# A cross-attention and routed feed-forward kernel: the attention loop written out, and the chunk pipelines of the light branch reordered

### What is the reference?

```python
x = x + xattn(layernorm(x), ctx)          # x (4, 1024, 512), ctx (4, 2048, 512), 8 heads of 64, mask all true
y = layernorm(x)
# the feed-forward of y, float32 throughout:
light = ff(y, gamma_l, w1_l, b1_l, w2_l, b2_l)      # 512 -> 256 -> 512
s = y @ routing_token
scores = coor_descent(s, n_iters=50, k=576)         # 50 rounds, each a logsumexp over a batch's 1024 tokens
selected = top_k(scores, 512)                       # in each of the 4 batches
heavy = ff(y[selected], gamma_h, w1_h, b1_h, w2_h, b2_h)   # 512 -> 2048 -> 512
x = x + y_ff, where y_ff = light, and heavy is added at the selected tokens

def ff(x, gamma, w1, b1, w2, b2):
    h = rmsnorm(x, gamma)
    return gelu(h @ w1.T + b1) @ w2.T + b2
```

### What was edited?

- `attend`: on each of the five engines the hardware loop over the 8 passes becomes 8 passes written out one after the other.
- `project_out`: a chunk is split two chunks ahead (`split_hi(c + 2)` and `split_lo(c + 2)` in chunk c), and its load of the attention's output is issued four chunks ahead.
- `light_and_route`: the subtraction that makes the lo part of the hidden layer moves from VectorE to GpSimd; the hi and lo parts get two buffers, z gets two, the results four PSUM banks (the transposed rows keep two); TensorE's order in a chunk is `hidden(c)` and then `turn(c + 1)` and `result(c - 1)` by turns; the routing steps of VectorE are laid out anew; only the first batch is ranked there, and its rows are gathered into the first buffer of z; the weights of the heavy branch are loaded at other places, and its gamma and bias 1 are loaded here.
- `heavy`: the other three batches are ranked in its first stages (24 tiles, two in a stage, where it was 16), their rows of scores loaded one by one into two buffers; the tokens of batch 1 are scattered only after that batch is ranked.

```diff
--- before
+++ after
@@ -749,7 +749,7 @@
                                          skip_group_check=True)
                 last.then_inc(pv_done, 1)

-            with again(nc, pe, B * HALVES) as it:
+            for it in range(B * HALVES):
...
@@ -857,12 +857,15 @@
                          ).then_inc(rt_loaded, 16)
             load_o(1)
             load_x(1)
+            load_o(2)
+            load_o(3)
             sp.dma_start(w1_raw[:, :, :], rows_by_tile(w1, KT)).then_inc(w_loaded[1], 16)
             sp.dma_start(w2_raw[:, :, :], rows_by_tile(w2, ML)).then_inc(w_loaded[2], 16)
             for c in range(LCHUNKS):
                 if c + 2 < LCHUNKS:
-                    load_o(c + 2)
                     load_x(c + 2)
+                if c + 4 < LCHUNKS:
+                    load_o(c + 4)
                 store_z(c)
...
@@ -886,8 +889,8 @@
             split_hi(1)
             for c in range(LCHUNKS):
                 u = c % 2
-                if 1 <= c < LCHUNKS - 1:
-                    split_hi(c + 1)
+                if c + 2 < LCHUNKS:
+                    split_hi(c + 2)
...
-                if 1 <= c < LCHUNKS - 1:
-                    split_lo(c + 1)
+                if c + 2 < LCHUNKS:
+                    split_lo(c + 2)
...
-        g_hi, g_lo = sb("g_hi", [P, ML, CH], F32R), sb("g_lo", [P, ML, CH], F32R)
+        g_hi, g_lo = sb("g_hi", [P, 2, ML, CH], F32R), sb("g_lo", [P, 2, ML, CH], F32R)
...
+            def hidden_lo(c, m):
+                pool.wait_ge(g_is_hi, c * ML + m + 1)
+                if c >= 2:
+
+                    pool.wait_ge(y_done, (c - 1) * TILE)
+                pool.tensor_tensor(g_lo[:, c % 2, m, :], g[:, m, :], f32(g_hi[:, c % 2, m, :]),
+                                   ALU.subtract).then_inc(g_is_lo, 1)
+
+            for c in range(BASES + 2):
+                hidden_lo(c, 0)
+                if c == BASES - 1:
+                    pool.wait_ge(bias_made, 4)
+                    pool.wait_ge(row_out, 16)
+                    pool.dma_start(row[:, :], score_row[0:N].rearrange("(a n) -> a n", a=1).partition_broadcast(P)
+                                   ).then_inc(row_in, 16)
+                hidden_lo(c, 1)
...
             pool.wait_ge(placed, 1)
-            load_row(1)
             scatter_tokens(pool, ranks, slots, 0, scattered)
+            hidden_lo(LCHUNKS - 1, 0)
+            hidden_lo(LCHUNKS - 1, 1)
             pool.wait_ge(scattered, 16 * NT_B)
             pool.dma_start(slot[:, 0:ST, :], slots[0:CHOSEN, :].rearrange("(t p) a -> p t a", p=P)
                            ).then_inc(slot_loaded, 16)
+
+            pool.wait_ge(turned, (LCHUNKS - 1) * KT)
             pool.wait_ge(slot_loaded, 16)
             for t in range(ST):
-                pool.indirect_dma_start(out=z_heavy[:, t, :], out_offset=None, in_=z_rows,
+                pool.indirect_dma_start(out=z[:, 0, t, :], out_offset=None, in_=z_rows,
                                         in_offset=by_token(slot, t)).then_inc(z_first, 16)
             pool.wait_ge(z_first, 16 * ST)
...
             def load_z(c):
-                if c:
-
-                    sp.wait_ge(turned, c * KT)
-                sp.dma_start(z[:, :, :], rows_of(z_rows, c)).then_inc(z_loaded, 16)
+                if c >= 2:
+
+                    sp.wait_ge(turned, (c - 1) * KT)
+                sp.dma_start(z[:, c % 2], rows_of(z_rows, c)).then_inc(z_loaded[c % 2], 16)

             def load_w1(n):
+                if n == KT:
+
+                    sp.wait_ge(placed, 1)
                 to, k = (heavy_w1_hi, heavy_w1_lo)[n // KT], n % KT
                 sp.dma_start(f32(to[:, k, :]), w1_split[n // KT, :, k * FH:(k + 1) * FH]).then_inc(w1_arrived, 16)
...
             load_z(1)
+            sp.dma_start(heavy_gamma_col[:, :], gamma_h).then_inc(heavy_loaded, 16)
+            sp.dma_start(heavy_b1_col[:, :], b1_h).then_inc(heavy_loaded, 16)
             for c in range(LCHUNKS):
-                load_w1(c)
-                if c:
-
-                    sp.wait_ge(out_stored, 16 * c)
-                    sp.dma_start(f32(heavy_w2[:, c - 1].rearrange("p a m d -> p (a m d)")),
-                                 w2_split[:, c - 1].rearrange("p a m d -> p (a m d)")).then_inc(w2_arrived, 16)
+                if c < LCHUNKS - 1:
+                    load_w1(c if c < KT else c + 1)
                 if c + 2 < LCHUNKS:
                     load_z(c + 2)
-                sp.wait_ge(out_done, (c + 1) * TILE)
-                sp.dma_start(rows_of(out_rows, c), x1[:, c]).then_inc(out_stored, 16)
-            sp.wait_ge(out_stored, 16 * LCHUNKS)
-            sp.dma_start(f32(heavy_w2[:, LCHUNKS - 1].rearrange("p a m d -> p (a m d)")),
-                         w2_split[:, LCHUNKS - 1].rearrange("p a m d -> p (a m d)")).then_inc(w2_arrived, 16)
+                if c >= 3:
+                    load_w2(c - 3)
+                if c >= 2:
+                    store_out(c - 2)
+            load_w1(KT)
+            for c in range(LCHUNKS - 2, LCHUNKS):
+                load_w2(c - 1)
+                store_out(c)
+            load_w2(LCHUNKS - 1)
             sp.wait_ge(w1_arrived, 16 * 2 * KT)
+            sp.wait_ge(heavy_loaded, 32)
...
             for c in range(LCHUNKS):
-                i = c * SLOTS_PER_CHUNK
-                for m in range(ML):
-                    hidden(c, m)
-                    beside_slot(i + m)
-                for n in range(KT):
-                    if c + 1 < LCHUNKS:
-                        turned_hi(c + 1, n)
-                    beside_slot(i + ML + n)
-                for t in range(TILE):
-                    beside_slot(i + ML + KT + t)
+                hidden(c, 0)
+                turned_hi(c + 1, 0)
+                turned_hi(c + 1, 1)
+                if c < BASES:
+                    act.wait_ge(levelled, rounds_of(c)[-1] + 1)
+                    act.activation(lg[:, :], level[:, :], ACT.Ln, scale=float(2 ** LIFT)).then_inc(logged, 1)
+                turned_hi(c + 1, 2)
+                turned_hi(c + 1, 3)
+                if c + 1 < BASES:
+                    exponent(c + 1)
+                if c + 1 == BASES:
+                    act.wait_ge(chosen_cut, 1)
+                    act.activation(chosen[:, :], above[:, :], ACT.Exp).then_inc(chosen_done, 1)
+                    act.wait_ge(chosen_done, 1)
+                    act.dma_start(score_row.rearrange("(n p) -> n p", p=P), chosen[:, :]).then_inc(row_out, 16)
+                hidden(c, 1)
...
-            def hidden_lo(c, m):
-                dve.wait_ge(g_is_hi, c * ML + m + 1)
-                dve.tensor_tensor(g_lo[:, m, :], g[:, m, :], f32(g_hi[:, m, :]),
-                                  ALU.subtract).then_inc(g_is_lo, 1)
-
...
-                for b in range(2):
-                    dve.wait_ge(row_in[b], 16)
-                    for t in range(NT_B):
-                        done = rank_tile(dve, ranks, junk, row, b, t, counted, done)
-                        yield
-                    place_tokens(dve, ranks, b, counted, done, added, placed)
+                dve.wait_ge(row_in, 16)
+                for t in range(NT_B):
+                    done = rank_tile(dve, ranks, junk, row, 0, t, counted, done)
                     yield
-
-            route_steps = routing()
-
-            def beside_slot(i):
-                for step in beside[i]:
-                    next(route_steps)
-
-            next(route_steps)
+                place_tokens(dve, ranks, 0, counted, done, added, 0, placed)
+                yield
...
+            def before_turned(c):
+
+                if c < BASES:
+                    rounds = len(rounds_of(c))
+                    step(2)
+                    add_y(c - 2, 2)
+                    step(2)
+                    add_y(c - 2, 3)
+                    step(3)
+                    step(rounds - 7)
+                else:
+                    ranks_here = 2 if c == BASES + 1 else 0
+                    if c == BASES:
+                        step()
+                    add_y(c - 2, 2)
+                    step(ranks_here)
+                    add_y(c - 2, 3)
+                    step(ranks_here)
+
+            def after_turned(c):
+                if c < LCHUNKS:
+                    turned_lo(c + 1, 0)
+                    turned_lo(c + 1, 1)
+                add_y(c - 1, 0)
+                if c < BASES:
+                    step()
+                if c < LCHUNKS:
+                    turned_lo(c + 1, 2)
+                add_y(c - 1, 1)
+                if c < LCHUNKS:
+                    turned_lo(c + 1, 3)
+                if c == BASES:
+                    step(3)
+                if c == BASES + 1:
+                    step(2)
+
+            step()
             dve.wait_ge(b2_loaded, 32)
             dve.wait_ge(bias_made, 3)
             dve.tensor_tensor(bias_row[32:33, :], row[32:33, 0:D], f32(bias_row[32:33, :]),
@@ -1346,64 +1383,67 @@
             dve.wait_ge(small_loaded, 32)
```

(169 more changed lines are left out.)

128 lines of the change are left out of this document (47 added, 81 removed).

### What does the profiler show before the change?

One profiled execution on the slowest core, in us unless ns is written; L12 is line 12 of the kernel. 1 busy time (PEld: TensorE's weight loads), 2 busy tenths in 40 slices (PEclk: granted clock), 3 DMA queues, 4 the chain that ended last, 5 costly groups with the idle time before them and its releaser, 6 DMA issues. The chain is left out here.

```text
span 2817.3 us, 50194 instructions
## 1 busy us (share of the span) xinstructions
PE 2523.3 (90%) x15584; PEld 2225.8 (79%) x15584; DVE 2024.0 (72%) x3859; ACT 1769.0 (63%) x3173; POOL 547.4 (19%) x676
## 2 busy tenths in 40 slices
PE   2799999999999999999999999999946575799998
PEld 2689889988988998898899889889935454588886
DVE  5589779978978997897899789689934476442232
ACT  3478768867876886787788588678834441111110
POOL 0013203221320232132023113212200001121110
PEclk7899999999999999999999999999968787899999
DMA  8421222132121213212131222303155254401100
GB/s 316 159 74 47 50 76 95 39 105 75 51 64 59 95 40 103 77 49 87 38 96 43 96 83 48 112 9 102 38 186 175 99 194 158 146 16 45 45 31 15
DMA packets 143363, 242.06 MB, mean 86 GB/s; under 512 B 33122, under 2 KB 69506, under 8 KB 138372
## 3 DMA queue, kind: packets, MB, share of 16 engines
q1 hardware_dynamic: 128980, 202.05, 22.4%
q0 software_dynamic: 9280, 22.07, 2.8%
q10 hardware_dynamic: 4848, 14.70, 1.3%
HBM read 177.77 MB, written 61.00 MB: 85 GB/s over the span
## 5 line engine op out<-in xcount | busy, mean ns | idle before, releaser
L633 DVE TENSOR_TENSOR b_ptlo<-b_ps,b_pthi 128x512 fp32r<-128x512 f32 x1024 | 661.0, 686 | 74.4 <-ACT b_pthi L566 66.7
L566 ACT ACTIVATE b_pthi<-b_ps 128x512 fp32r<-128x512 f32 x1024 | 596.3, 598 | 144.6 <-PE b_ps L730 116.9
L730 PE MATMUL b_ps<-ident,b_probs 128*128 128x128 f32 x4096 | 592.9, 273 | 9.3 <-DVE b_ptlo L633 7.2
L745 PE MATMUL b_ps<-b_pthi,b_vs 128*128 128x256 f32 x2048 | 586.4, 312 | 5.4 <-DVE b_ptlo L633 5.4
L555 ACT ACTIVATE b_probs<-b_probs,b_lowest 128x1024 f32<-128x1024 f32 x512 | 584.9, 1143 | 9.7 <-DVE b_lowest L620 9.7
L745 PE MATMUL b_ps<-b_ptlo,b_vs 128*128 128x256 f32 x2048 | 520.8, 280 | 0.0
L730 PEld LDWEIGHTS b_ps<-ident,b_probs 128*128 128x128 f32 x4096 | 473.8, 140 | 49.7 <-DVE b_ptlo L633 15.4
L745 PEld LDWEIGHTS b_ps<-b_pthi,b_vs 128*128 128x128 f32 x2048 | 386.1, 189 | 14.8 <-DVE b_ptlo L633 8.7
L745 PEld LDWEIGHTS b_ps<-b_ptlo,b_vs 128*128 128x128 f32 x2048 | 388.2, 190 | 5.2
L620 DVE CUSTOM_DVE_ANT_0 b_probs<-b_ps,b_mask_add,b_lowest 128x1024 f32<-128x1024 f32 x256 | 327.6, 1280 | 38.0 <-DVE b_lowest L620 35.7
L710 PE MATMUL b_ps<-b_ks,b_qhi 128*128 128x512 f32 x1024 | 330.0, 403 | 8.6 <-DVE b_lowest L620 8.6
(11 more groups left out here) (179 smaller groups left out, 3633.0 us busy)
## 6 DMA issues: line engine op xcount, KB each, us to landing
raw<-ctxT SPq DMA_DIRECT2D x18, 1024.0 KB, 5.8
b_mask_in<-mask SPq DMA_DIRECT2D x64, 256.0 KB, 3.7
b_raw<-ctxT SPq DMA_DIRECT2D x16, 1024.0 KB, 6.6
w_hi_heads<-w_split SPq DMA_DIRECT2D x8, 1536.0 KB, 8.4
w_lo_heads<-w_split SPq DMA_DIRECT2D x8, 1536.0 KB, 12.1
a_xin<-x SPq DMA_DIRECT2D x8, 1024.0 KB, 7.0
xnT<-a_xt ACTq DMA_DIRECT2D x8, 1024.0 KB, 4.2
b_raw<-xnT SPq DMA_DIRECT2D x8, 1024.0 KB, 6.5
```

Source lines behind the costliest of these rows:

```text
L566: act.activation(pthi[:, g % RING, :], ps[:, TB + g % TBANKS, :], ACT.Copy).then_inc(pt_hi, 1)
L633: dve.tensor_tensor(ptlo[:, g % RING, :], ps[:, TB + g % TBANKS, :], f32(pthi[:, g % RING, :]), ALU.subtract).then_inc(pt_lo, 1)
L730: last = pe.transpose(ps[:, TB + g % TBANKS, m * NB + nt * P:m * NB + (nt + 1) * P], probs[:, j % 2 * NT + nt, col:col + P], ident[:, :])
L745: last = pe.matmul(ps[:, OB, 0:NB], vs[:, 2 * d + m, j % HALF, :], pt[:, v % RING, m * NB:(m + 1) * NB], start=(d == 0 and m == 0 and pt i ...
```

### How fast was the old version?

| | before |
|---|---|
| median of 3 runs | 2809.75 us |
| profiled execution, its own time | 2818.93 us |
| its span | 2817.3 us, 50194 instructions |
| TensorE matmul busy | 2523.3 us (90%) |
| VectorE busy | 2024.0 us (72%) |
| ScalarE busy | 1769.0 us (63%) |
| GpSimd busy | 547.4 us (19%) |
| mean granted TensorE clock | 0.949 |

### Faster or slower?

Run time went down by 4.6%.

The changed kernel takes 2684.77 us (median of 4 runs, 2680.47 to 2685.69), against 2812.7 us (4 runs) of the kernel before beside it: a ratio of 0.9544, 95% interval 0.9521 to 0.9567, so 128 us less. The forecast was 2701 us, between 2668 and 2738.

A forecast was written before the change was run, and what follows sets the result against it. TensorE was taken to bound the kernel in the attention and heavy branch, waiting between them for the engines that split its operands. Terms of 39, 34, 28 and 8 us sum to 109 us, so 2701 us, between 2668 and 2738.

The forecast's parts named there:

- The loop edges: Attention: written out, an edge loses TensorE's wait and most of the slow products, 5.5 of about 7.5 us, 7 times: 39 us.
- The output projection: Six lo-part waits and slow products, 55 us in all; split two chunks ahead, with other engines and transfers close behind: 34 us.
- The light branch: Look-ahead and four result banks remove waits for PSUM and hidden lo part; VectorE's serial chain paces five chunks: 28 us.
- The start of the heavy branch: The 7.7 us wait there came behind small loads that are now early: 8 us.
- The additional ranking in the heavy branch: The 8 additional ranking tiles in the heavy branch fit into VectorE's idle time.
- The way to a slower kernel: Written-out code stalls on instructions, or VectorE, held by GpSimd and stiff in order, paces both blocks: 2825 us; slower 0.02.

### Why was the prediction right on the sum, and where its terms missed?

The kernel became 128 us faster (2684.8 against 2812.7 us); 109 us had been forecast. The main cause is that TensorE no longer stands still, nor runs at the lower clock behind its stops, in three blocks. The output projection is 52.8 us shorter, since its operands are split two chunks ahead; the attention is 41.0 us shorter in the two traces that were compared, some 31 us in the median of runs, since no engine crosses a loop edge any more; the light branch is 40.1 us shorter. With the projection's look-ahead alone the kernel was 53 us faster (ratio 0.9813), with the attention's loop alone written out 31 us (ratio 0.9896). The light branch's part was not timed alone and is read from the block lengths. That the sum came out near is in part luck: the output projection and the light branch gave 31 us more than forecast, while the loop edges gave some 8 us less by the clock, and the start of the heavy branch 8 us less.

**The loop edges: forecast 39 us, measured 41.0 in the traces and 31 by the clock.** The size was read from a trace in which six of seven edges stopped TensorE for 4.44 to 5.11 us. In two other traces of the same loop four of seven stopped it for 1.50 to 2.21 us only, and the attention took 1933.9 and 1941.6 instead of 1944.4 us. So the term was right for that one execution and, by the median of runs, a quarter too large. The picture behind it, that TensorE stands still at its own jump, was only a part of it. With TensorE's loop alone written out it crossed every edge in at most 0.29 us, and the kernel gained 7 us; TensorE then waited 19.8 us for VectorE's splits within the passes. With the loops of all engines written out it gained 31 us. What the loops of the others cost is in part a load of ScalarE's activation table of 1.28 us, which stands at the start of each pass in the loop and is gone from there in the written-out code. The Trainium skill says in "Runtime: NRT & Kernel Launch", section "Instruction fetch mechanics", that instructions are prefetched in sequence and that a taken branch to a page out of the current window makes the engine wait until that page has been fetched by DMA. By that rule, stops at every edge and none in written-out code are what one expects; the traces agree, with stops of 1.5 to 5.6 us in the loops and at most 0.15 us in the changed kernel. That a stop is a fetch is not shown by any run here, nor why it has two lengths.

**The output projection: forecast 34 us, measured 52.8.** This is the term that was mis-sized most. Gross it had been put at 55 us: six waits of about 6 us, 37.1 us, and slow products behind each. Those products cost 2.3 us the first time (groups of four started 1.87, 1.70 and 1.47 us apart at 2108.51 us, 0.91 when fast), and TensorE's busy time in the block fell by 15.7 us in all, from 104.5 to 88.8 us; with the waits that is the 52.8 us. The step that failed was the discount from 55 to 34 us, for ScalarE, VectorE and the transfers that would close in behind TensorE. In the trace after, TensorE was busy 88.81 of 88.9 us at a granted clock of 0.98 (0.84 before), ScalarE 59.5, VectorE 65.4, and the transfers moved 249 GB/s at a DMA share of 0.72. Those busy times could be read ahead of time: the engines had 66.8 and 59.6 us of work in this block before, against TensorE's 87 us at full clock (384 products, 0.905 us for four).

**The light branch: forecast 28 us, measured 40.1.** The waits named were the right ones. 38.7 us for PSUM and 11.8 us for the hidden lo part became 3.0 us for the lo part and 17.4 us for the splits of the next chunk's rows, and TensorE idled 20.5 us instead of 52.1; the other 8.5 us are products that ran at a clock of 0.91 instead of 0.83. VectorE is on the path of what is left: with its 16 subtractions of 0.68 us given back, the block took 150.3 instead of 144.3 us. It was taken to be a harder limit than it is. One term was missing from the forecast: the ranking of one of the two batches left the block. VectorE spent 26.7 us on ranking in it before and 14.3 us after, and the longest wait for PSUM, 15.5 us up to 2357.47 us, fell into the first of the two rankings (2346.19 to 2363.94 us). Everything but the move to GpSimd together, the order of the chunk, the buffers and banks, the new places of the routing steps and the ranking moved out, carries 34.1 us; how these divide it no run shows. GpSimd adds 6.0 us on top of them, and in the old order it brought 3.2 us.

**The start of the heavy branch: forecast 8 us less, measured none.** The wait behind late small loads did vanish: the heavy branch ran 6.5 us shorter, from 378.0 to 371.5 us. But the barrier ahead of it opened 13.9 us after the last product of the light branch, where it had been 5.9. The forecast had not followed the chain of the first batch. Before, the batch was ranked and its first scatter went out at 2365.95 us, 56 us ahead of the light branch's last product; its rows were there in time. Now the scatter goes out at 2267.51 us, 19 us ahead of that product, and from there it is 33.3 us over scatter, slots and gather to the first transpose. In two other kernels with different ends of the block it was 33.7 and 34.0 us, and with the last store of the light branch taking 4.6 instead of 10.6 us to land (and two loads moved behind it) the wait was still 14.6 us. The chain has also become slower in its new place: from the first scatter to the last row landed it took 26.3 us before and takes 31.7 us now. The four gathers took 3.4 to 3.8 us from issue to landing before, with no large transfer under way, and take 5.9 to 7.0 us now, beside a load and a store of 1 MB. In the changed kernel the last store and the load behind it end 0.1 us after the chain, so both would have to be earlier for a shorter wait. From the last light product to the first heavy matmul it was 19.0 us and is 20.1 us.

**The additional ranking in the heavy branch.** The forecast had the 8 more tiles fit into VectorE's idle time. They do, as far as TensorE shows: it has no wait for the heavy branch's hidden lo part in the trace after.

**The way to a slower kernel.** It was written-out code that stalls on its instruction stream, or GpSimd's subtractions and a stiff order that pace both blocks, giving 2825 us. Neither came. TensorE was busy 1876.9 of 1903.4 us in the attention, with 0.3 us of waits on issue in all. GpSimd's part cost something, told below, but never the gain.

### What carries over to other kernels?

A wait of a few microseconds in each of many chunks can be paid twice, by the wait (37.1 us in the output projection) and by the slow products behind it (15.7 us), and here a look-ahead of one more chunk took away both. Before a part of such a gain is written off to the engines behind, set their busy time in the block against TensorE's at full clock. A loop edge is crossed by every engine, so look at what each of them does there (ScalarE's table load is one such thing), and do not judge it from one execution. When work is taken out of a block, count what the engine it leaves gains. When the end of a block comes sooner, follow its whole chain to the next barrier: shortening a block uncovers the chains that used to end inside it, and more than one of them can end at the same time.

### What did the runs show of the hardware?

GpSimd's subtractions held up some of VectorE's operations, not all. In the changed kernel a subtraction of GpSimd (`d_g_lo`, 128x512 from two SBUF operands) took 1.30 us. VectorE's rounds beside it, in order of time:

```profile
2165.92 0.33 DVE L1301 TENSOR_SCALAR_CACHE_REDUCE d_least<-d_e,d_level 32x128 f32<-32x128 f32 x1
...
2166.18 2.54 POOL L1127 TENSOR_TENSOR d_g_lo<-d_g,d_g_hi 128x512 fp32r<-128x512 f32 x2 [8.78 <-ACT d_g_hi L1224]
...
2166.53 0.99 DVE L1306 CUSTOM_DVE_ANT_0 d_own<-d_spread,d_same 32x32 f32<-32x32 f32 x1
...
2167.57 0.33 DVE L1301 TENSOR_SCALAR_CACHE_REDUCE d_least<-d_e,d_level 32x128 f32<-32x128 f32 x1
...
2168.18 0.58 DVE L1306 CUSTOM_DVE_ANT_0 d_own<-d_spread,d_same 32x32 f32<-32x32 f32 x1
```

```profile
L1306 DVE CUSTOM_DVE_ANT_0 d_own<-d_spread,d_same 32x32 f32<-32x32 f32 x49 | 14.3, 292 | 1.7
```

```profile
L1299 DVE CUSTOM_DVE_ANT_0 d_own<-d_spread,d_same 32x32 f32<-32x32 f32 x49 | 8.8, 179 | 1.7
```

The second fence is the group of `d_own` in the changed kernel, the third the same group with the lo part on VectorE. The operation with two tensor operands took 0.99 and 0.58 us instead of 0.18 and ended at 2167.5 and 2168.8 us, as GpSimd's two subtractions did (2166.18 us and 2.54 us for both); the one with a single tensor operand stayed at 0.33. Over 49 rounds that is 292 against 179 ns, 5.5 us given back of the 11 us that the move took off VectorE. The only other group that grew clearly also reads two SBUF operands, the ranking's step over `row` and `before`, with 3.7 us against 2.8 for 8 operations; the additions that read PSUM and one SBUF operand did not. The Trainium skill, "SBUF — State Buffer", section "SBUF: two separate sides", states that VectorE and GpSimd share a pair of ports as an exclusive lock held for a whole instruction, which a VectorE operation with two SBUF inputs needs against a GpSimd operation that reads SBUF. The trace agrees, with the durations above.

TensorE's clock fell after all of the long stops at the loop edges and after some of the short ones. In the three traces with the loop, all 12 stops of 4.44 to 5.61 us were followed by products at the lower of the two levels (1.2 GHz, granted clock 0.50; 1.87 us from the start of the first to that of the fifth). Of the 9 stops of 1.50 to 2.21 us four were too (1.50, 1.63, 1.73 and 2.05 us; granted clock 0.50 to 0.52), and five were followed by products at 2.4 GHz (1.51, 1.55, 1.68, 2.02 and 2.21 us; granted clock 1.00, 1.03 us for the same). So the length of a short stop does not decide it; what does, these runs do not show.
